# Max-gather tiles moved one turn earlier in VectorE's schedule, and each chunk begun with first halves of two blocks

**Profile.** How to read it: one execution, slowest core, us unless ns; L and a number is a source line. 1 busy time by engine, 2 the same in 40 slices (tenths; PEclk the granted TensorE clock), 3 DMA queues, 4 the chain that set the end, 5 groups by cost and what they waited for, 6 DMA issues and landing times.

```text
span 4317.3 us, 76718 instructions
## 1 busy us (share of the span) xinstructions
PE 3767.2 (87%) x29444; PEld 3617.1 (84%) x29444; DVE 2540.5 (59%) x5496; ACT 1611.6 (37%) x3554; POOL 2479.4 (57%) x2511
## 2 busy tenths in 40 slices
PE   7999999999999999979789886388878887888895
PEld 6999999999999999968788886277778777777895
DVE  5778887888878821053263263635456545454567
ACT  6778877878778531120120121111111111111114
POOL 4999989999899500253544553665553454555300
PEclk9999999999999999978799897567778877777798
DMA  7999999999999977756567665255556555555562
GB/s 250 393 393 386 381 362 393 374 379 381 363 389 377 360 280 293 268 186 239 205 243 257 246 244 193 75 185 194 198 194 234 214 212 193 197 203 206 216 260 89
DMA packets 401346, 1155.42 MB, mean 268 GB/s; under 512 B 36717, under 2 KB 56110, under 8 KB 401006
## 3 DMA queue, kind: packets, MB, share of 16 engines
q1 hardware_dynamic: 360096, 1082.21, 67.1%
q0 software_dynamic: 31360, 64.29, 5.0%
q10 hardware_dynamic: 9550, 4.69, 0.4%
HBM read 874.19 MB, written 276.86 MB: 267 GB/s over the span
## 4 chain that ended last, share of the span: by engine, by line
PE 73%; DVE 13%; issue 8%; another core or an unknown queue 2%; ACT 2%; POOL 1%; DMA 0%; DVEq 0%; ACTq 0%; SPq 0%; POOLq 0%
PE psT L752 18%; PE psU L668 17%; PE psT L784 16%; PE psT L656 8%; PE psU L752 6%; PE psU L784 5%; DVE D L1497 2%; DVE agg L1715 1%; DVE HT L1711 1%; DVE W L1715 1%; POOL D L502 1%; POOL GR L510 0%; DVE GR L1894 0%; DVE X L2043 0%
## 5 line engine op out<-in xcount | busy, mean ns | idle before, releaser
L502 POOL TENSOR_TENSOR D<-D,iota 128x512 f32<-128x512 f32 x1024 | 1311.7, 1311 | 103.7 <-ACT D L926 82.0
L784 PE MATMUL psT<-ATS,PIECES 128*128 128x129 f32 x6144 | 1006.0, 309 | 242.7 <-issue 140.9
L784 PEld LDWEIGHTS psT<-ATS,PIECES 128*128 128x128 f32 x6144 | 897.9, 220 | 312.7 <-issue 251.7
L668 PE MATMUL psU<-HB,ATS 128*128 128x129 f32 x8192 | 1005.6, 276 | 17.5 <-ACT ATS L919 15.4
L668 PEld LDWEIGHTS psU<-HB,ATS 128*128 128x128 f32 x8192 | 957.3, 192 | 25.9 <-ACT ATS L919 19.5
L752 PE MATMUL psT<-GR,PIECES 128*128 128x129 f32 x6144 | 874.3, 289 | 92.0 <-issue 88.0
L752 PEld LDWEIGHTS psT<-GR,PIECES 128*128 128x128 f32 x6144 | 800.3, 203 | 125.0 <-issue 123.7
L1497 DVE MAX8 D<-D 128x8 f32<-128x512 f32 x1024 | 642.7, 682 | 236.5 <-POOL D L502 228.7
L510 POOL DMA_INDIRECT D<-h_table,idx_own x628 | 606.1, 965 | 151.0 <-issue 129.2
L522 POOL MEMSET D<- 128x384 uint8 x487 | 211.8, 435 | 836.2 <-DVEq L60 781.7
L919 ACT ACTIVATE ATS<-psT 128x512 f32<-128x512 f32 x1024 | 556.6, 597 | 250.2 <-PE psT L656 200.9
(11 more groups left out here) (413 smaller groups left out, 2893.6 us busy)
## 6 DMA issues: line engine op xcount, KB each, us to landing
PIECES<-adj_turned SPq DMA_DIRECT2D x512, 1024.0 KB
PIECES<-in_adj SPq DMA_DIRECT2D x256, 1024.0 KB
adj_turned<-ATS SPq DMA_DIRECT2D x512, 512.0 KB, 7.7
D<-h_table,idx_own POOLq DMA_INDIRECT x628
h_table<-HB ACTq DMA_DIRECT2D x8, 512.0 KB, 5.0
D<-h_table,idx_pool POOLq DMA_INDIRECT x215
out_x<-X SPq DMA_DIRECT2D x3, 1024.0 KB, 5.1
ATS<-h_table,idx_pool POOLq DMA_INDIRECT x117
```

The source lines that it names most:

```text
L502: pool.tensor_tensor(key, key, iota[:, :], ALU.mult).then_inc(keyed, 1)
L668: last = nc.tensor.matmul(sum4(r), AT[K % NAT][:, b * GROUP + r * P:b * GROUP + (r + 1) * P], HB[:, j, :], start=(j == 0 and r % 2 == 0), ...
L784: last = nc.tensor.matmul(acc(h, r), block_of(slot, b, r), Hc[par % 2][:, jj, :], start=(jj == 0 and opens(r)), stop=(jj == CT - 1 and clo ...
```

**Starting point.**

- median of 3 runs: 4316.18 us (4315.01 to 4319.88)
- profiled execution: 4319.18 us, span 4317.3 us
- TensorE matmul busy: 3767.2 us (87%)
- VectorE busy: 2540.5 us (59%)
- ScalarE busy: 1611.6 us (37%)
- GpSimd busy: 2479.4 us (57%)
- mean granted TensorE clock: 0.878
- line 784 (chunk phase), into psT and psU: 6144 and 2048 records, 1006.0 and 383.3 us

**Task.**

```python
# layer 2: for each row the 32 largest entries of adj, then the max over those rows of h
h = einsum('ni,oi->no', x, W) + b
_, topk_idx = top_k(adj, 32)
x = x + max(h[topk_idx], axis=1)
# layer 3: needs relu(layernorm(x)) of ALL rows, as columns of the product
h = relu(layernorm(x))
a = eye(n) + adj
D = 1 / sqrt(sum(a, axis=1))
a = a * D[:, None] * D[None, :]
r2 = sum(h * h, -1); gamma = min(2 / (1 - r2), 1e7)
aggr = (a * gamma / sum(a * (gamma - 1), -1)) @ h      # the large product
...                                                    # tanh, artanh, @ W + b, relu, tanh by row
```

**Modification.** VectorE: `far_tile` of chunk tile 0 to 3 moves from turns 2 to 5 to turns 1 to 4 of chunks 1 to 15, and with it `invert_root` and the staging of the next list. The own rows of a group, two in turn 0 and two in turn 1 before, are now two in turn 6 of the chunk before and two in turn 0 (for chunk 1 all four in turn 0). The list's length is loaded once per group instead of once per tile. TensorE: chunks 1 to 14 open as the first and last did, with the first halves of spans 0 and 1 once two tiles are made, and then the second halves; slots 1 and 2 are handed back together.

```diff
-            def span_half(i, j, par, h, kk):
+            def span_half(i, j, par, h, kk, s=0):
                 slot = 2 * h + kk
-                pe.wait_ge(piece_loaded[slot], i * (16 * NSG) + j * 16 + (par * 8 * NSG + loaded(PIECES_L1)))
+                pe.wait_ge(piece_loaded[slot], i * (16 * NSG) + j * 16 + (par * 8 * NSG + 8 * s + loaded(PIECES_L1)))
...
             def chunk_spans(i, par):
+                pe.wait_ge(tiles_made, i * (2 * CT) + (par * CT + CT // 2))
+                pe.sem_inc(carrier["pe"], 1)
+                pe.wait_ge(sums_added, i * (2 * NSG) + (par * NSG + 1))
+                pe.sem_inc(carrier["pe"], 1)
+                span_half(i, 0, par, 0, 0).then_inc(piece_multiplied, 1)
+                pe.wait_ge(sums_added, i * (2 * NSG) + (par * NSG + 2))
+                pe.sem_inc(carrier["pe"], 1)
+                span_half(i, 0, par, 1, 0)
                 pe.wait_ge(tiles_made, i * (2 * CT) + (par + 1) * CT)
                 pe.sem_inc(carrier["pe"], 1)
-                with pe.Fori(0, NSG // 2) as j:
+                span_half(i, 0, par, 0, 1).then_inc(piece_multiplied, 2)
+                span_half(i, 0, par, 1, 1).then_inc(piece_multiplied, 1)
+                with pe.Fori(0, NSG // 2 - 1) as j:
                     for h in range(2):
-                        pe.wait_ge(sums_added, i * (2 * NSG) + j * 2 + (par * NSG + h + 1))
+                        pe.wait_ge(sums_added, i * (2 * NSG) + j * 2 + (par * NSG + h + 3))
                         for kk in range(2):
-                            span_half(i, j, par, h, kk).then_inc(piece_multiplied, 1)
+                            span_half(i, j, par, h, kk, SGG).then_inc(piece_multiplied, 1)
...
                     own = far_own[par][:, r * FAR_OWN:(r + 1) * FAR_OWN, :]
-                    if u:
-                        dve.wait_ge(x_ready, u - r)
+                    dve.wait_ge(x_ready, u - r)
...
-            def far_tile(t):
+            def far_length(g):
+                return dve.value_load(CTL[0:1, 1, g:g + 1], min_val=1, max_val=FAR_POOL)
+
+            def far_tile(t, n):
                 g, r = t // TPG, t % TPG
                 par = g % 2
-                n = dve.value_load(CTL[0:1, 1, g:g + 1], min_val=1, max_val=FAR_POOL)
                 dve.wait_ge(x_ready, t)
...
-                    if c and m < 2:
-                        far_own_rows(c * CT + 2 * m, 2)
-                    r = m - 2 if c else m
+                    if c and m == 0:
+                        far_own_rows(c * CT + (2 if c > 1 else 0), 2 if c > 1 else TPG)
+                    r = m - 1 if c else m
                     if 0 <= r < CT:
-                        (far_tile if c else late_tile)(c * CT + r)
+                        if c == 0:
+                            late_tile(r)
+                        else:
+                            if r == 0:
+                                length = far_length(c)
+                            far_tile(c * CT + r, length)
                     if 0 < r <= CT:
                         invert_root(c * CT + r - 1)
                     if r == CT:
                         stage_list(NG + c + 2)
+                    if m == NSG - 2 and 0 < c < CHUNKS - 1:
+                        far_own_rows((c + 1) * CT, 2)
```

**Forecast.** TensorE was taken to hold the chunk phase, limited by gathers and chunk-start waits; 34.9 us of waits plus 6 x 3 us of restarts gave 53 us, with small adjustments 48 us off: 4268 us, range 4245 to 4298.

**Outcome.** The kernel needs nearly the same time, 0.34% more.

The changed kernel takes 4340.91 us median (4323.24 to 4351.19, 31 runs), the kernel before 4325.31 us (4314.32 to 4347.74, 31 runs in the same sessions). The ratio is 1.0034, 95% interval 1.0025 to 1.0043: slower by a third of a per cent, where 48 us less had been forecast.

A forecast was written before the change was run, and what follows sets the result against it.

The forecast's parts named there:

- what the long turns cost: Chunk phase, turns reducing lists in three parts: 34.9 us of TensorE waits plus six restarts of 3 us, 53 us in sum.
- restart term: After each of six waits for ScalarE's last tile, TensorE's slow restart costs about 3 us.
- the six waits: At chunk starts TensorE waits for ScalarE's last tile, 34.9 us in 6 waits; these should go.
- The step that failed: With tiles in turns 1 to 4 the last is finished some 7 to 10 us earlier, so the six waits should go.
- turn 1 lies in the slow stretch: Turn 1 of a chunk runs while TensorE is slow, where VectorE has idle time for a tile.
- the slow stretch would move a turn earlier: TensorE's loss while GpSimd issues gathers (34 matmul records in 13 us) stays; only its place moves one turn earlier.
- The named danger: Slots handed back 3.6 us late starve TensorE 3 to 4 us in 14 chunks; about 4335 us; slower given 0.05.

**Why the prediction was wrong.**

The main cause, stated outright: tiles, staging and gathers are one ring (the end of a group's tiles lets VectorE stage a list and so starts the gathers, the gathers slow TensorE, and TensorE's next sums start the next tiles), and moving tiles and staging together turned the ring by one turn without shortening it. TensorE's 34.9 us of waits for the last tile went, but its waits for VectorE's sums rose from 8.7 to 45.1 us. So nothing was won. What makes the kernel slower on top of this, by the counts of the traces, is that TensorE does less while GpSimd gathers: 214 matmul records in a stretch of gathers instead of 229, thirteen times. With the long turns (those with lists reduced in three parts) taken out of both kernels, so that such waits hardly matter, the changed kernel is still 11 us behind (4293.32 against 4282.35 us), and its stretches hold 213 records against 229.

**Right: what the long turns cost.** The prediction priced the waits and restarts that come from turns with lists reduced in three parts at 53 us. With the third parts left out the kernel before got 53 us faster (0.9878, 0.9856 to 0.9900, that is 43 to 62 us; medians 4282.35 against 4338.09 us). The sum was sound as a price, and that the two numbers are equal is luck. Its restart term was 3 us each; the trace gives 2.6 us: behind the six waits, in which TensorE stood 4.8 to 7.1 us, the granted clock was 0.50 to 0.54 for 5 us, and 64 records took 9.4 to 10.1 instead of 7.15 us. And the edit also took away the 8.7 us of waits for sums and a third of the reducing.

**Wrong: that the change would win it.** The step that failed reads: with the tiles in turns 1 to 4 the last one is finished a turn earlier, so the six waits should go, and their 53 us come off the time. The waits for the tile did go. But a tile turn with a list in three parts takes 10 us and a span of products 7.2 us, and TensorE can be only two spans ahead of VectorE's sums, as there are two sets of banks. Four such turns in a row held TensorE back in each place that was run; if not at the tiles, then at the banks. The prediction gave the removed wait no successor. TensorE's own part of the change, put into the kernel before by itself, shows it: waits for tiles gone, 48.4 us of waits for sums instead, and a time of 1.0003 (0.9982 to 1.0024) of the kernel before.

**Wrong: turn 1 lies in the slow stretch.** The prediction read from the old trace that VectorE is idle in turn 1 while the gathers slow TensorE, and put a tile there. It also said that the slow stretch would move a turn earlier, and did not put the two together. In the changed kernel the gathers of one chunk ended at 3318.0 us and turn 1 began at 3319.7 us: the tile stood behind the slow stretch. In the mean of thirteen stretches the first tile turn began 6.6 us before the end of the gathers, against 8.3 us in the kernel before; the overlap that was forecast did not come. The test is the staging moved one turn later and nothing else. It made the changed kernel some 29 us faster (0.9966 of the kernel before instead of 1.0034), and the kernel before, with its tiles where they were, some 25 us faster (0.9943); the first tile turn then began 15.5 and 17.7 us before the end of the gathers. The ring gets shorter when the gathers start later after the four tile turns (8.4 and 8.8 us instead of 6.1 us in the mean), since the next tiles then come to lie beside them. That the tiles stand earlier adds nothing that the runs could tell from zero.

**Not seen: fewer products in the gather stretch.** In the kernel before the gathers begin when TensorE is at the start of a chunk (0 to 0.2 spans in), in the changed one when it is in the last of the eight spans (7.0 to 7.7 spans in). TensorE then runs at full rate for 131 records before and 109 after, and from there to the end of the gathers at some 2.5 records per us in both, against 9.0 at full rate. Fifteen records fewer in each of thirteen stretches, made up later at 9.0 per us, come to 15 / 9.0 x 13 = 22 us as an upper estimate; measured are 11 to 15 us. The traces say where the rest is. Means of twelve rounds, each from one start of the gathers to the next; "lost" is the time between the gathers in excess of what its records take at full rate:

| kernel | round, us | records in the gathers | records between them | lost between them, us |
|---|---|---|---|---|
| before | 93.6 | 231 | 281 | 6.1 |
| changed | 94.8 | 214 | 298 | 5.5 |
| before, staging one turn later | 92.7 | 239 | 273 | 5.8 |
| changed, staging one turn later | 93.2 | 217 | 295 | 4.0 |
| before, long turns out | 90.7 | 230 | 281 | 3.3 |
| changed, long turns out | 91.8 | 213 | 296 | 2.9 |

The gathers themselves take 56 us in every row. In each pair the change lost less time between the gathers (0.4 to 1.8 us in a round), and paid more for the 16 to 22 records that it had not made during them (1.7 to 2.5 us). Each row is one execution (the two of the changed kernel with an edit are the fastest of theirs), and no run gave the records back alone, so this is an account and not an experiment. These means leave out the thirteenth stretch, hence 231 here and 229 above.

The loss comes with VectorE's part of the change (put in alone 1.0029, 1.0009 to 1.0050, with 219 records). TensorE's new order lowers the records as well (220) without a time that can be told from zero.

**Open: what ends the full-rate run sooner.** It is not the wait at the chunk's start that the kernel before has: with long turns out of it there is no such wait and the run is still 131 records (123 against 126 by a stricter cut). It is not the clock: in the changed kernel TensorE was down to 14 records in 4 us while the granted clock was 1.00, and the clock fell to 0.50 behind that; and behind a wait, ahead of the slowing, TensorE made 23 records in 5 us at 0.50, nearly twice the 2.5 per us that it makes during the gathers. It is not the jumps of TensorE's loops: the Trainium skill (Runtime: NRT & Kernel Launch, Instruction fetch mechanics) says that instructions are fetched ahead in sequence and that a taken branch whose target lies outside the pages at hand breaks this. With TensorE's two loops of the chunks written out, so that no branch of theirs is taken, the full-rate runs were 129 and 111 records (120 and 108 by the stricter cut) and the two kernels 0.30% apart. The trace shows no releaser for these gaps, only "issue". A late fetch of instructions from memory does not explain them either: in the chunk phase of the kernel before TensorE's instruction queue moved 2 packets with the loops and 56 with the loops written out, and the slow stretches were there in both. What holds TensorE while GpSimd gathers stays open.

**The named danger did not decide.** The prediction's way to a slower kernel was slots handed back late that starve TensorE of pieces. TensorE's part alone, which holds that late hand-back, cost nothing that could be measured. The time came out on the slower side, to which the prediction gave 0.05, for another reason.

**What to carry to other kernels.**

A wait at a hand-over is worth its length only if nothing else holds the same engine a few microseconds later: ask which limit is next (here the two sets of banks behind 10 us turns), and price the sum of both waits. Where work, its trigger and the slow-down that the trigger brings form a ring, moving all of it by one step gains nothing; change one distance in the ring, as the later staging did in one line. When a run is half won, count the work that the limiting engine gets done in each phase (records per stretch), and not only its waits.

**What the runs showed of the hardware.**

While GpSimd issued indirect gathers, one about every 1.4 us, TensorE's fp32 products fell from 9.0 to some 2.5 records per us, although the DMA share was only 0.17 in one such window. It was not kept waiting for pieces: TensorE's program waits for a piece once in 32 records, and the gaps came after two to six records, mostly. The fall began 11 to 20 us after the first gather. The gaps ended within about 2 us of the last one, and the full rate was back some 4 to 5 us behind it in most stretches. The granted clock followed the fall (1.00, then 0.56, then 0.50 in the changed kernel; 1.00, 0.88, 0.50 in the kernel before) and did not lead it. Instruction packets had no part in it that the trace shows: TensorE's instruction queue moved 2 in the chunk phase of the kernel before and 4 in that of the changed one.

When TensorE stood still for 4.8 to 7.1 us and was busy before, the granted clock was at 0.50 to 0.54 over the next 5 us, and each such restart cost 2.6 us.
